# A bias product in every middle head, and scores issued one chunk ahead, in an eight-core attention and experts kernel

## The chip, the cores and the metric

The kernel runs on the 8 cores of one Trainium2 chip. Every core runs the same program on its own half of one batch element: 512 queries against 1024 keys. The metric is the device time of the slowest core in microseconds (us), and the times shown are medians of several runs.

## The reference, cut to what matters

```python
def _rpe_bias(T, w1, b1, w2, b2):
    rel = sign(pos_i - pos_j) * log1p(|pos_i - pos_j|)
    return transpose(relu(rel[..., None] * w1[0] + b1) @ w2 + b2, (2, 0, 1))

def attention(x, ...):                       # x (4, 1024, 128), 16 heads of 8
    q, k, v = split(layernorm(x) @ w_qkv + b_qkv)
    scores = q @ k.T / sqrt(8) + _rpe_bias(...)
    return softmax(scores) @ v @ w_out + b_out

def experts(x, ...):                         # 8 experts, hidden 256, the two best by router logits
    out = sum_e gate_e * ((silu(x @ w_gate[e]) * (x @ w_up[e])) @ w_down[e])

x = x + attention(layernorm(x), ...)
x = x + experts(layernorm(x), ...)
```

The bias of a score depends on the difference of the two positions only, so one row of 1536 numbers per head holds it.

## The kernel before, in words

**Start.** Normalise, project, split queries and keys into three bf16 planes each, and compute the bias rows of all heads (stored to HBM and read back skewed, as a table `tab` of 128 x 1408 for each head).

**Attention.** A head u has 4 maximum steps and 8 chunks k of 128 keys; a step is g = 8u + k, 128 in all. A maximum step (`score_max`, L892) multiplies one tile of 128 queries by all 1024 keys; VectorE adds `tab` and takes the row maximum (`take_max`, L673). When a head's four maxima are there, GpSimd splits them into two bf16 numbers (`split_maxima`, L416 and L418), TensorE turns them (`transpose_shift`, L940), and ScalarE copies them into two rows of the head's queries (`copy_shift`, L525), so that the score product subtracts them. A chunk's scores (`score_exp`, L910) go to one of two PSUM banks, ScalarE writes their exponential to one of 13 buffers (L548), and the exponential of the bias is multiplied in from a second table `etab` (made by ScalarE in two pieces per head, `make_etab`, L521). Who multiplies is written per chunk in a pattern: M is GpSimd (L427), D is VectorE (L699), and P is TensorE, which adds the bias itself to the scores by an fp32 product with the identity (L915), from rows loaded for that chunk (`load_chunk_bias`, L306). P needs no multiplication. Head 0 and head 15 have patterns of their own without P; even heads between have MDMPDMDM and odd heads MDMMDMDM.

**Order.** TensorE's order is written out by hand. It goes in rounds of four chunks: four scores with the maximum steps that fall to them (one behind each even chunk, for a later head), a head's transposes of shifts behind chunk 6, the transposed outputs of an earlier head behind chunk 2 (`transpose_head`, L945), and then the product with the values (`values_product`, L932) of four chunks that are six steps back. The two score banks are used in turns, and the transposes of shifts take a turn too: a turn waits until the user two turns back has been read by ScalarE (`wait_bank`). So a score waits for the exponential two chunks back. ScalarE's order is by hand as well: behind the exponential of chunk 0 the copy of an older head's outputs (`copy_ot`, L531), behind that of chunk 3 and of chunk 7 a piece of a later head's `etab`, behind that of chunk 4, in heads 6 to 13, a copy of experts' weights (L509), and behind that of chunk 6 the copy of the shifts. GpSimd does its multiplications in order of chunks and the split behind chunk 2. SyncE issues all loads in one queue: for each head a table, queries and keys, a chunk's bias where the pattern has a P, and in heads 2 to 7 a half of the experts' weights.

**End.** Outputs are normalised, projected and added; a second layer norm, the router, and the eight experts follow (gate and up products, sigmoid on ScalarE, products on VectorE, down product).

Of the kernel before, what the change touches and what calls it, by code (L numbers as in the profile page):

```python
# [18 lines left out]
HEADS, DH = 16, 8  # L19
# [5 lines left out]
KC = SEQ // P  # L25
# [5 lines left out]
TABW = NREL - P  # L31
# [3 lines left out]
STEPS = HEADS * KC  # L35
# [6 lines left out]
BEHIND = 1  # L42


OT_COPY_AT, NORM_AT, SHIFT_AT = 0, 2, 6
PROBS = 13
ETABS = 3
IDLE, IDLE2, IDLE3 = 13, 15, 1
GROUP = 4
EXP_AT, EXP_COLS = (7, 3), TABW // 2  # L50
WEIGHTS_AT, WEIGHTS_FROM = 4, 6
WEIGHTS_LOADED, TAIL_LOADED = {2: (0, 0), 3: (1, 0), 4: (0, 1), 5: (1, 1), 6: (2, 0), 7: (2, 1)}, 8
W_PIECES = 4
# [5 lines left out]


FIRST_BY = "MMMDDDMM"
BIAS_BY = ("MDMPDMDM", "MDMMDMDM")
P_AT = BIAS_BY[0].index("P")
LAST_BY = "DDDDDDDD"


def pattern(h):

    return FIRST_BY if h == 0 else LAST_BY if h == HEADS - 1 else BIAS_BY[h % 2]


def by(g):

    return pattern(g // KC)[g % KC]


def done_before(kind, g):

    return sum(by(i) == kind for i in range(g))
# [7 lines left out]
def chunk_bias_before(h):  # L87

    return sum(has_chunk_bias(i) for i in range(h))


def max_steps_at(g):

    start = QT + AHEAD + g
    ahead = [start] if 0 <= g and start < 2 * QT else [(g - PHASE) // 2 + LEAD] if g >= 0 and g % 2 == PHASE else []
    if start >= 2 * QT:
        ahead = [a for a in ahead if a >= 2 * QT]
    return [a for a in ahead if a < MAX_STEPS]
# [6 lines left out]
def turn_of(g):  # L105

    return g + 1 + min(HEADS - 1, (g - SHIFT_AT - 1) // KC + 1)


def shift_turn(h):  # L110

    return 0 if h == 0 else turn_of((h - 1) * KC + SHIFT_AT) + 1


def build(nc, x_keys, x_queries, rpe_pack, w_pack, row_pack, w_last, w_gate, w_up, w_down, out):
# [4 lines left out]
    with ExitStack() as ctx:  # L120
# [173 lines left out]
        def loads(h):  # L294

            return h // 4 if h % 4 < 2 else h // 4 + 1
# [17 lines left out]
        with nc.Block() as block:  # L314
# [155 lines left out]
            def _(act):  # L470
# [34 lines left out]
                def copy_weights(piece):  # L505

                    i, cols = piece % 2, slice(piece // 2 * W_COLS, (piece // 2 + 1) * W_COLS)
                    act.wait_ge(w_loaded[i], (piece // W_PIECES + 1) * 16)
                    nc.scalar.copy(w_high[i][:, cols], w_raw[i][:, cols]).then_inc(w_high_ready, 1)  # L509
# [3 lines left out]
                def make_etab(h, part):  # L513

                    if part == 0:
                        act.wait_ge(tab_loaded[h % 2], (h // 2 + 1) * 16)
                        if h >= ETABS:
                            act.wait_ge(pool_multiplied, done_before("M", (h - ETABS + 1) * KC))
                            act.wait_ge(dve_multiplied, done_before("D", (h - ETABS + 1) * KC))
                    cols = slice(part * EXP_COLS, (part + 1) * EXP_COLS)  # L520
                    nc.scalar.activation(etab[h % ETABS][:, cols], tab[h % 2][:, cols], ACT.Exp).then_inc(etab_made, 1)  # L521

                def copy_shift(h):
                    act.wait_ge(shift_in_ps, h + 1)
                    nc.scalar.copy(qst[h % 4][SHIFT_AT_ROW:KROWS, :], shift_ps[shift_turn(h) % 2]).then_inc(shift_copied, 1)  # L525

                def copy_ot(h):
                    act.wait_ge(pv_done, (h + 1) * KC)
                    if h >= 2:
                        act.wait_ge(norm_in_ps, h - 1)  # L530
                    nc.scalar.copy(ot_sb[h % 2][:, :], ot_ps[h % 2]).then_inc(ot_copied, 1)  # L531
# [9 lines left out]
                make_etab(1, 0)  # L541
                for g in range(STEPS + OT_COPY_AT + 1):
                    u, k = g // KC, g % KC
                    if g < STEPS:
                        act.wait_ge(exp_scores, g + 1)
                        if g >= PROBS:
                            act.wait_ge(pv_done, g - PROBS + 1)
                        nc.scalar.activation(prob[g % PROBS][:, :], exp_ps[turn_of(g) % 2], ACT.Exp).then_inc(exp_done, 1)  # L548
                    if k == SHIFT_AT and u + 1 < HEADS:
                        copy_shift(u + 1)  # L550
                    if k == OT_COPY_AT and u >= 2:
                        copy_ot(u - 2)
                    if k == EXP_AT[0] and u + 2 < HEADS:
                        make_etab(u + 2, 0)
                    if k == EXP_AT[1] and u + 1 < HEADS:
                        make_etab(u + 1, 1)
                    if k == WEIGHTS_AT and 0 <= u - WEIGHTS_FROM < 2 * W_PIECES:
                        copy_weights(u - WEIGHTS_FROM)

# [259 lines left out]
            def _(pe):  # L819
# [60 lines left out]
                def score_max(a):  # L880
                    u, q = a // QT, a % QT
                    if q == 0:
                        pe.wait_ge(cleared, min(u + 1, 4))
                        if u < 2:
                            pe.wait_ge(picked, 3 * (u + 1))
                            pe.wait_ge(q_full_ready, 1)
                        else:
                            pe.wait_ge(qk_loaded[u % 4], loads(u) * HEAD_LOADS)
                    if a >= 2:
                        pe.wait_ge(max_done, a - 1)  # L890
                    for c in range(2):
                        last = nc.tensor.matmul(max_ps[a % 2][:, c * 512:(c + 1) * 512],  # L892
                                                qst[u % 4][0:ROWS, q * P:(q + 1) * P],
                                                kst[u % 4][0:ROWS, c * 512:(c + 1) * 512], start=True, stop=True)
                    last.then_inc(max_scores, 1)
# [4 lines left out]
                def wait_bank(turn):  # L900

                    if turn >= 2:
                        pe.wait_ge(*users[turn - 2])

                def score_exp(g):
                    u, k = g // KC, g % KC
                    if k == 0:
                        pe.wait_ge(shift_copied, u + 1)
                    wait_bank(turn_of(g))
                    last = nc.tensor.matmul(exp_ps[turn_of(g) % 2], kst[u % 4][0:KROWS, k * P:(k + 1) * P],  # L910
                                            qst[u % 4][0:KROWS, :], start=True, stop=by(g) != "P")
                    if by(g) == "P":
                        n = chunk_bias_before(u)
                        pe.wait_ge(chunk_loaded[n % 2], (n // 2 + 1) * 16)
                        last = nc.tensor.matmul(exp_ps[turn_of(g) % 2], ident[:, :], chunk_bias[n % 2][:, :],  # L915
                                                start=False, stop=True)
                    last.then_inc(exp_scores, 1)
# [18 lines left out]
                def transpose_shift(h):  # L936
                    wait_bank(shift_turn(h))
                    pe.wait_ge(shifts_ready, h + 1)
                    for q in range(QT):
                        last = nc.tensor.transpose(shift_ps[shift_turn(h) % 2][:, q * P:(q + 1) * P], shifts[:, q, :], identb[:, :])  # L940
                    last.then_inc(shift_in_ps, 1)

                def transpose_head(h):
                    pe.wait_ge(ot_copied, h + 1)
                    nc.tensor.transpose(norm_ps[h % 2], ot_sb[h % 2][:, :], ident[:, :]).then_inc(norm_in_ps, 1)  # L945
# [29 lines left out]
                for a in range(QT, QT + AHEAD):  # L975
                    score_max(a)
                transpose_shift(0)
                for base in range(0, STEPS + GROUP, GROUP):
                    for g in range(base, base + GROUP):
                        u, k = g // KC, g % KC  # L980
                        if g < STEPS:
                            score_exp(g)
                        for a in max_steps_at(g):
                            score_max(a)
                        if k == SHIFT_AT and u + 1 < HEADS:
                            transpose_shift(u + 1)
                        if k == NORM_AT and u >= 2:
                            transpose_head(u - 2)
                    for g in range(base - LAG, base - LAG + GROUP):
                        if g >= 0:  # L990
                            values_product(g)
# [138 lines left out]
```

## Time and profile before

| | us |
|---|---|
| median of 3 runs (lowest to highest) | 218.37 (217.33 to 219.25) |
| the profiled execution, its own time | 218.43 |
| its span on the slowest core, core 7 | 216.6 |
| spans of the eight cores | 208.4 to 216.6 |

The profiled execution is the one that all rows below come from. Its time is 1.83 us above the span of its slowest core, and 0.06 us above the median of the runs. Times in the rows are counted from the start of a core's span, and each core has its own trace. PE is TensorE, PEld its weight load, DVE VectorE, ACT ScalarE, POOL GpSimd. The granted clock of TensorE is 1.00 at 2.4 GHz and 0.50 at 1.2 GHz.

### The profile page before, as it was taken

To read this page: it belongs to the slowest core of one execution; us is meant where nothing else is said; L and a number is where in the kernel's file an instruction comes from. 1 tells how busy PE (TensorE), PEld (TensorE's weight loads), DVE (VectorE), ACT (ScalarE), POOL (GpSimd) and SP (SyncE) were. 2 spreads that over 40 slices of the span, in tenths; PEclk is the share of its full clock that TensorE was granted. 3 is DMA by queue.
4 is the path that set the end of the run, shared out by engine and by line. 5 is a ranking of instruction groups with operands and counts; after the bars stand their busy time and mean duration, and the time that the engine had idled before them with its cause. 6 is when DMAs were issued, how large, how long until landed. Compare 5 with 4: busy or idle time off the path is not lost.

```text
span 216.6 us, 4858 instructions; the slowest of 8 cores (208.4 to 216.6 us)
## 1 busy us (share of the span) xinstructions
PE 194.4 (90%) x1748; PEld 114.1 (53%) x1748; DVE 176.5 (81%) x371; ACT 130.0 (60%) x239; POOL 135.6 (63%) x156
## 2 busy tenths in 40 slices
PE   6677997999999999999999999996999898999993
PEld 6443552244454444435444443542458786888983
DVE  6872768996999999999799999998272658788885
ACT  2114555676899798898998998996553122322320
POOL 8540402786989989999899999999505276300000
PEclk9955797556999999999999999999557999999999
DMA  6408334426368748828852454600000000000001
GB/s 141 121 18 224 125 149 149 144 72 197 85 201 248 213 160 271 242 78 277 223 185 88 154 149 148 143 6 0 3 0 3 0 0 0 3 0 2 0 3 48
DMA packets 8258, 23.15 MB, mean 107 GB/s; under 512 B 1034, under 2 KB 2618, under 8 KB 8234
## 3 DMA queue, kind: packets, MB, share of 16 engines
q1 hardware_dynamic: 8090, 22.60, 35.9%
q10 hardware_dynamic: 144, 0.23, 0.5%
q8 instruction: 14, 0.23, 0.4%
q14 instruction: 10, 0.08, 0.2%
HBM read 21.29 MB, written 1.54 MB: 105 GB/s over the span
## 4 chain that ended last, share of the span: by engine, by line
PE 55%; ACT 16%; POOL 10%; issue 9%; DVE 7%; ACTq 0%; POOLq 0%; DVEq 0%
ACT prob L548 10%; PE ps L910 9%; PE ps L932 9%; POOL prob L427 7%; PE ps L892 7%; PE ps L1052 6%; PE ps L1039 3%; PE ps L831 3%; PE ps L1041 3%; PE ps L1040 3%; PE ps L853 3%; ACT tables L521 3%; PE ps L940 2%; PE ps L847 2%; PE ps L825 1%
## 5 line engine op out<-in xcount | busy, mean ns | idle before, releaser
L427 POOL TENSOR_TENSOR prob<-prob,tables 128x512 f32<-128x512 f32 x68 | 99.5, 1487 | 10.3 <-ACT prob L548 9.8
L673 DVE CUSTOM_DVE_ANT_0 ps<-ps,tables 128x1024 f32<-128x1024 f32 x64 | 77.6, 1233 | 8.4 <-PE ps L892 7.1
L548 ACT ACTIVATE prob<-ps 128x512 f32<-128x512 f32 x128 | 73.2, 601 | 17.5 <-PE ps L910 8.7
L910 PE MATMUL ps<-qst,kst 98*128 98x512 bf16 x128 | 53.5, 430 | 4.1 <-ACT prob L548 1.7
L699 DVE TENSOR_TENSOR prob<-prob,tables 128x512 f32<-128x512 f32 x53 | 44.8, 852 | 5.9 <-ACT prob L548 5.9
L892 PE MATMUL ps<-kst,qst 72*128 72x512 bf16 x128 | 41.3, 408 | 1.7 <-DVE row_max L673 1.0
L932 PE MATMUL ps<-prob,vall 128*32 128x128 f32 x1024 | 39.1, 299 | 0.0
L932 PEld LDWEIGHTS ps<-prob,vall 128*32 128x32 f32 x1024 | 29.0, 119 | 13.5 <-POOL prob L427 6.1
L910 PEld LDWEIGHTS ps<-qst,kst 98*128 98x128 bf16 x128 | 12.5, 100 | 37.0 <-ACT prob L548 23.0
L521 ACT ACTIVATE tables<-tables 128x704 f32<-128x704 f32 x32 | 24.9, 782 | 0.0
L572 ACT ACTIVATE prob<-ps 128x512 f32<-128x512 f32 x16 | 9.6, 598 | 24.5 <-PE ps L1041 22.8
L892 PEld LDWEIGHTS ps<-kst,qst 72*128 72x128 bf16 x128 | 12.9, 104 | 12.2 <-issue 4.4
L1052 PEld LDWEIGHTS ps<-w_raw,tables 128*128 128x128 f32 x128 | 16.4, 191 | 1.7 <-DVE tables L809 0.6
L1052 PE MATMUL ps<-w_raw,tables 128*128 128x128 f32 x128 | 16.6, 275 | 0.4 <-DVE tables L809 0.4
L805 DVE TENSOR_TENSOR prob<-ps,prob 128x512 f32<-128x512 f32 x16 | 11.0, 689 | 6.8 <-ACT prob L572 6.8
L1039 PE MATMUL ps<-yt_high,w_high 128*128 128x512 f32 x30 | 13.0, 434 | 0.8 <-DVE tables L809 0.8
L416 POOL CAST shifts<-row_max 128x4 bf16<-128x4 f32 x16 | 6.8, 427 | 10.2 <-DVE row_max L673 9.8
L525 ACT COPY qst<-ps 2x512 bf16<-2x512 bf16 x16 | 9.3, 578 | 6.1 <-PE ps L940 5.6
L437 POOL TENSOR_TENSOR w_low<-w_raw,w_high 128x256 fp32r<-128x256 f32 x16 | 11.2, 732 | 2.5 <-DVE yt_low L761 2.5
L809 DVE TENSOR_TENSOR tables<-ps,prob 128x512 f32<-128x512 f32 x16 | 11.1, 692 | 1.2
L1041 PE MATMUL ps<-yt_high,w_low 128*128 128x512 f32 x30 | 11.8, 394 | 0.0
L1040 PE MATMUL ps<-yt_low,w_high 128*128 128x512 f32 x30 | 11.8, 393 | 0.0
(133 smaller groups left out, 201.0 us busy)
## 6 DMA issues: line engine op xcount, KB each, us to landing
tables<-bias_rows SPq DMA_DIRECT2D x16, 704.0 KB, 5.8
kst<-k_planes SPq DMA_DIRECT2D x14, 144.0 KB
rest<-bias_rows SPq DMA_DIRECT2D x7, 256.0 KB, 5.4
w_raw<-w_gate SPq DMA_DIRECT2D x2, 512.0 KB, 6.0
w_raw<-w_up SPq DMA_DIRECT2D x2, 512.0 KB, 6.6
w_raw<-w_down SPq DMA_DIRECT2D x2, 512.0 KB, 7.1
qst<-q_planes SPq DMA_DIRECT2D x42, 24.0 KB
k_planes<-kp SPq DMA_DIRECT2D x1, 768.0 KB, 3.5
```

The source lines that it names most:

```text
L427: pool.tensor_tensor(prob[g % PROBS][:, :], prob[g % PROBS][:, :], etab[u % ETABS][:, k * P:k * P + QUERIES], ALU.mult).then_inc(pool_mult ...
L521: nc.scalar.activation(etab[h % ETABS][:, cols], tab[h % 2][:, cols], ACT.Exp).then_inc(etab_made, 1)
L548: nc.scalar.activation(prob[g % PROBS][:, :], exp_ps[turn_of(g) % 2], ACT.Exp).then_inc(exp_done, 1)
L673: nc.vector.tensor_tensor_reduce(out=max_ps[a % 2], in0=max_ps[a % 2], in1=tab[u % 2][:, q * P:q * P + SEQ], scale=1.0, scalar=-3.0e38, op ...
L699: nc.vector.tensor_tensor(prob[g % PROBS][:, :], prob[g % PROBS][:, :], etab[u % ETABS][:, k * P:k * P + QUERIES], ALU.mult)\
L892: last = nc.tensor.matmul(max_ps[a % 2][:, c * 512:(c + 1) * 512], qst[u % 4][0:ROWS, q * P:(q + 1) * P], kst[u % 4][0:ROWS, c * 512:(c + ...
L910: last = nc.tensor.matmul(exp_ps[turn_of(g) % 2], kst[u % 4][0:KROWS, k * P:(k + 1) * P], qst[u % 4][0:KROWS, :], start=True, stop=by(g) ! ...
L932: last = nc.tensor.matmul(ot_ps[u % 2][VW * j:VW * j + VW, :], vall[:, k, u, :], prob[g % PROBS][:, j * P:(j + 1) * P], start=k == 0, stop ...
L1039: nc.tensor.matmul(gu_ps[c][i], w_high[i][:, cols], yt_high[:, :], start=True, stop=False)
L1040: nc.tensor.matmul(gu_ps[c][i], w_high[i][:, cols], yt_low[:, :], start=False, stop=False)
L1041: last = nc.tensor.matmul(gu_ps[c][i], w_low[i][:, cols], yt_high[:, :], start=False, stop=True)
L1052: last = nc.tensor.matmul(down_ps[(2 * e + part) % 4][:, q % 2 * P:(q % 2 + 1) * P], hidden[e % HB][c][:, q * P:(q + 1) * P], w_raw[2][:, ...
```

## The change

Four edits. The odd middle heads get the pattern of the even ones, so that all of heads 1 to 14 have a P at chunk 3, in place of an M in seven of them. TensorE's rounds are moved by one chunk: the first score of the next four is issued ahead of the values' product, with the steps that go with it. The transposes of shifts move from behind chunk 6 to behind chunk 5, and so does ScalarE's copy of them. ScalarE makes the first piece of a table behind the exponential of chunk 0 (of the next head, instead of chunk 7 for the head after that), ahead of the copy of outputs, and the second piece ahead of the exponential of chunk 3 instead of behind it.

```diff
-OT_COPY_AT, NORM_AT, SHIFT_AT = 0, 2, 6
+OT_COPY_AT, NORM_AT, SHIFT_AT = 0, 2, 5
...
-EXP_AT, EXP_COLS = (7, 3), TABW // 2
+EXP_AT, EXP_COLS = (0, 3), TABW // 2
...
-BIAS_BY = ("MDMPDMDM", "MDMMDMDM")
+BIAS_BY = ("MDMPDMDM", "MDMPDMDM")
...
                     u, k = g // KC, g % KC
+                    if k == EXP_AT[1] and 0 <= u < HEADS - 1:
+                        make_etab(u + 1, 1)
                     if g < STEPS:
                         act.wait_ge(exp_scores, g + 1)
...
                     if k == SHIFT_AT and u + 1 < HEADS:
                         copy_shift(u + 1)
+                    if k == EXP_AT[0] and 1 <= u < HEADS - 1:
+                        make_etab(u + 1, 0)
                     if k == OT_COPY_AT and u >= 2:
                         copy_ot(u - 2)
-                    if k == EXP_AT[0] and u + 2 < HEADS:
-                        make_etab(u + 2, 0)
-                    if k == EXP_AT[1] and u + 1 < HEADS:
-                        make_etab(u + 1, 1)
...
                 transpose_shift(0)
+                def score(g):
+
+                    u, k = g // KC, g % KC
+                    if g < STEPS:
+                        score_exp(g)
+                    for a in max_steps_at(g):
+                        score_max(a)
+                    if k == SHIFT_AT and u + 1 < HEADS:
+                        transpose_shift(u + 1)
+                    if k == NORM_AT and u >= 2:
+                        transpose_head(u - 2)
+
+                score(0)
                 for base in range(0, STEPS + GROUP, GROUP):
-                    for g in range(base, base + GROUP):
-                        u, k = g // KC, g % KC
-                        if g < STEPS:
-                            score_exp(g)
-                        for a in max_steps_at(g):
-                            score_max(a)
-                        if k == SHIFT_AT and u + 1 < HEADS:
-                            transpose_shift(u + 1)
-                        if k == NORM_AT and u >= 2:
-                            transpose_head(u - 2)
+                    for g in range(base + 1, base + GROUP + 1):
+                        score(g)
                     for g in range(base - LAG, base - LAG + GROUP):
                         if g >= 0:
                             values_product(g)
```

## Rows read from the trace of the kernel before

**Rows 1.** Span and mean granted clock of three of the eight cores.
```profile
core 3: 208.4 us, clock 0.950
core 4: 216.3 us, clock 0.912
core 7: 216.6 us, clock 0.896
```
**Rows 2.** Windows of core 7: length, busy us of each engine, granted clock, DMA.
```profile
100.00:140.00 40.00, 38.02 (x457) 18.15 (x459) 37.70 (x71) 36.07 (x70) 38.65 (x35) 1.00 0.57 174
```
**Rows 3.** Values' products and bias products on PE, core 7: start, length.
```profile
57.30 1.08 PE L932 MATMUL ps<-prob,vall 128*32 128x128 f32 x32
...
132.39 1.08 PE L932 MATMUL ps<-prob,vall 128*32 128x128 f32 x32
136.30 1.08 PE L932 MATMUL ps<-prob,vall 128*32 128x128 f32 x32
139.52 1.08 PE L932 MATMUL ps<-prob,vall 128*32 128x128 f32 x32
143.43 1.08 PE L932 MATMUL ps<-prob,vall 128*32 128x128 f32 x32
146.51 1.02 PE L915 MATMUL ps<-rest,ident 128*128 128x512 f32 x2
147.46 1.08 PE L932 MATMUL ps<-prob,vall 128*32 128x128 f32 x32
```
**Rows 4.** Timeline of core 7, the round of chunks 4 to 7 of one head.
```profile
103.26 0.39 PE L910 MATMUL ps<-qst,kst 98*128 98x512 bf16 x1
103.48 0.60 PE L892 MATMUL ps<-kst,qst 72*128 72x512 bf16 x2
103.69 0.60 ACT L548 ACTIVATE prob<-ps 128x512 f32<-128x512 f32 x1
104.18 0.61 ACT L509 CAST w_high<-w_raw 128x512 fp32r<-128x512 f32 x1
104.33 0.10 PEld L910 LDWEIGHTS ps<-qst,kst 98*128 98x128 bf16 x1 [0.53 <-ACT prob L548]
105.39 0.38 PE L940 MATMUL ps<-identb,shifts 128*2 128x128 bf16 x4 [0.23 <-ACT prob L548]
105.81 0.58 ACT L525 COPY qst<-ps 2x512 bf16<-2x512 bf16 x1
106.15 1.08 PE L932 MATMUL ps<-prob,vall 128*32 128x128 f32 x32
107.16 0.39 PE L910 MATMUL ps<-qst,kst 98*128 98x512 bf16 x1
```
**Rows 5.** GpSimd's multiplications in 60 to 145 us, core 7.
```profile
L427 POOL TENSOR_TENSOR prob<-prob,tables 128x512 f32<-128x512 f32 x51 | 75.8, 1514 | 2.9 <-ACT prob L548 2.5
```
**Rows 6.** Windows of core 7, the early stage at half clock.
```profile
40.00:50.00 10.00, 10.00 (x68) 3.97 (x67) 8.83 (x13) 6.68 (x12) 7.15 (x10) 0.50 0.45 122
```
**Rows 7.** Timeline of core 7: the last split of maxima and its transposes.
```profile
150.79 0.65 POOL L418 TENSOR_TENSOR shifts<-row_max,shifts 128x4 bf16<-128x4 f32 x1
...
151.58 0.58 PE L940 MATMUL ps<-identb,shifts 128*2 128x128 bf16 x4 [1.63 <-POOL shifts L418]
```
**Rows 8.** Values' products of core 4, first and last of the final five.
```profile
148.83 1.08 PE L932 MATMUL ps<-prob,vall 128*32 128x128 f32 x32
...
160.84 1.52 PE L932 MATMUL ps<-prob,vall 128*32 128x128 f32 x48
```
**Rows 9.** The product of core 3 that answers to core 4's at 148.83.
```profile
143.82 1.08 PE L932 MATMUL ps<-prob,vall 128*32 128x128 f32 x32
```
**Rows 10.** Windows late in the span, core 7.
```profile
155.00:160.00 5.00, 4.64 (x39) 1.92 (x37) 2.77 (x6) 2.94 (x6) 0.00 (x0) 0.50 0.00 0
```
**Rows 11.** A window later in the span, core 4.
```profile
175.00:180.00 5.00, 4.70 (x14) 3.46 (x14) 2.65 (x17) 1.07 (x3) 0.81 (x3) 0.66 0.00 0
```
**Rows 12.** Waits of core 4 for tables, 40 to 150 us: total, times, longest.
```profile
DVE ps L673 <- DMA tables<-bias_rows: 5.3, 4, 1.8
```

## The prediction

> **What bounds the kernel now.** I read the spans of the cores first, because the time is that of the slowest [rows 1]. Core 7 needs 216.6 us at a mean clock of 0.896, core 3 only 208.4 us at 0.950: some of the time is a clock that falls on some cores and not on others. Then the windows. In 100 to 140 us, at full clock, PE is busy 38.02 of 40 us, POOL 38.65, DVE 37.70 and ACT 36.07 [rows 2]. Four engines are nearly full, so shares don't say which one sets the pace.
>
> The pace is in the starts of the values' products [rows 3]. From 57.30 to 147.46 lie 12 heads: 90.16 us, 7.51 us a head. Two heads are four rounds, and between 132.39 and 147.46 they take 3.91, 3.22, 3.91 and 4.03 us. The reader is to see that the times repeat, and ask what adds up to them.
>
> It is a chain between PE and ACT, and one round shows its links [rows 4]. A score issued at 103.26 lets its exponential start at 103.69 (0.43 later), that takes 0.60, and at 104.33 the score two chunks on may load: 1.07 us from a score to the next one in the same bank. I call this a **link**. Other terms: a score product takes 0.22 of PE (103.26 to 103.48), a maximum step twice that, 0.44, a gap of 0.10 lies ahead of the values, whose product takes 1.01 (106.15 to 107.16); the bias product takes 0.85, which is 146.51 to 147.46 less the gap [rows 3]. ACT starts its next instruction about 0.50 after an exponential (103.69 to 104.18), and 0.60 after a copy of the shifts.
>
> Check of the method on the kernel before. A round of chunks 0 to 3 without P is a link to chunk 2, that score, its maximum step, chunk 3's score and the values: 1.07 + 0.22 + 0.44 + 0.22 + 0.10 + 1.01 = 3.06, against 3.22 (the transposed outputs stand in it too). With P, 0.85 more than the 3.22: 4.07, against 4.03. The round of chunks 4 to 7: the exponential of chunk 4 at 0.43, weights' copy 0.50 behind it, two exponentials 0.50 apart, the last done at 0.43 + 1.50 + 0.60 = 2.53, score 7 at 2.57, then 0.22 + 0.10 + 1.01: 3.90, against 3.91. So from head 6 the chain alone gives the pace, and POOL, though it looks full, merely keeps up.
>
> **The change, part by part.**
>
> **TensorE's rounds.** After it, a round X holds chunks 5, 6, 7 and the next head's 0, a round Y holds 1 to 4. In X the first score is chunk 5; the transposes of shifts take the other bank's turn at once; chunk 6 must wait for the exponential of 5 (one link, 1.07, in which PE has only 0.22 and the transposes to do); chunk 7 has the turn that the shifts' copy frees; chunk 0 must wait for the exponential of 6 (a second link). Then come 0.22, the maximum step behind chunk 0 with 0.44, the gap 0.10 and the values 1.01: 1.07 x 2 + 1.77 = 3.91, plus 0.03 because the exponential of 6 stands behind the copy on ACT (0.43 + 0.50 + 0.60 = 1.53, where the link alone has 1.50): 3.94. In Y chunk 3 waits for the exponential of 1 (one link), then 0.22, the bias 0.85, chunk 4's 0.22, its maximum step 0.44, 0.10 and 1.01: 3.91. A head is then 7.85 us in place of 7.51, and 12 heads cost 12 x 0.34 = **+4.1 us**. The score that is issued ahead of the values lets ACT work during them, but that ACT time is not what is late: the fourth score has to wait for a link first, and the values wait behind it in PE's order. Bounds: 7.51 unchanged (0) if the second link in X is hidden in some way, 7.95 (+5.3) if ACT's copy follows the exponential by 0.60 and not 0.50.
>
> **The bias product** is seven times 0.85 on PE, in the sum above. On POOL it takes away seven multiplications of 1.51 [rows 5], 0.76 a head: POOL's 38.65 of 40 us is 7.26 a head now and would be 6.5, under 7.85. DVE's 37.70 of 40 is 7.08 a head and stays. Neither is on the path any more, so this gains nothing in the steady stage.
>
> **In the start** PE is busy 10.00 of 10 us at a granted clock of 0.50 [rows 6], and head 1 lies there. Its new bias product costs twice 0.85 = 1.7 at that clock, and the score and maximum step that go ahead of the values another 0.2: **+1.9**; from 0.85 (if the clock has risen by then) to 2.2.
>
> **At the end of attention** the old kernel waits: the split of the last maxima ends at 151.44, and PE has sat 1.63 us for it [rows 7]. On core 4, at full clock, the final products run from 148.83 to 160.84, 12.0 us [rows 8]. After the change, without maximum steps and with POOL ahead: X is 3.94 less 0.44 = 3.50; Y of head 15, without P, shift and maxima, 1.07 + 0.50 (chunk 4 behind the exponential of 2) + 0.22 + 0.10 + 1.01 = 2.90; the last X, with three scores and no shift, 1.07 + 0.22 + 0.10 + 1.01 = 2.40; then 1.3 as now. 10.1, so **-1.9**, from -1.2 to -2.3 (VectorE's eight multiplications of the last head may be late).
>
> **ACT's tables and copies.** A piece of a table behind chunk 0 falls into the values' product: between the exponential's issue and the next score's exponential lie 0.22 + 0.44 + 0.10 + 1.01 = 1.77 us, for one piece (0.78) and the copy of outputs (0.27). The second piece stands ahead of chunk 3's exponential, where ACT waits for the bias product anyway. The weights' copy falls under the values after chunk 4. All cost 0; without their cover, up to 1 us a head. The piece at chunk 0 waits for multiplications two heads back, which are long done; behind it queue the copy of outputs and chunk 1's exponential.
>
> **The split of maxima.** PE now asks for it 0.22 into X. POOL can start the multiplication of chunk 2 about 1.65 into Y, 1.51 long, and the two parts of the split then take 0.6 to 0.9: done 3.8 to 4.1 into Y, asked for at 4.13. ACT can't copy before 0.93 into X anyway, so 0.25 more is free. I take 0; behind it queue all scores, and a late POOL costs its lateness, at worst the 1.6 seen [rows 7], in single heads.
>
> **Loads.** Seven more of 256 KB in SP's queue, each ahead of a half of the weights in heads 2 to 7 and of the next table. Core 4 waits 5.3 us in four waits for tables now [rows 12], and reaches its product at 148.83 where core 7 has it at 147.46: they cost 1.4 us there. Afterwards a table may be late by about 2 us before PE waits, as DVE has 0.7 us a head to spare, so I take 0; the bounds are -1.4 (the old waits vanish) and +2.8 (three times the old cost).
>
> **The clock.** From the 147.46 product core 7 runs 69.1 us to its end, and from the same product core 4 runs 67.5 (148.83 on), core 3 64.6 (143.82 on) [rows 1, 3, 8, 9]. Core 7 has a stretch at 0.50 right after PE's wait [rows 10], core 4 one later, about the second layer norm [rows 11], core 3 none. So an early fall costs 4.5 us and a late one 2.9. The wait before the early fall shrinks, PE's sparse last rounds stay. I take the late one for the slowest core.
>
> **Sum.** Core 7's product at 147.46 comes 1.9 + 4.1 later, 153.46. The rest is 64.6 - 1.9 + 2.9 = 65.6. Span 219.1; with the 1.83 around it, **220.9 us**, 1.1% over the profiled 218.43, which agrees with the median of 218.37. With the early fall it is 222.5. The tables' waits don't matter to this sum, as core 4 comes to the same pace.
>
> **The rivals.**
>
> **POOL's relief sets the pace (faster).** POOL is the fullest engine, and the bias product takes 0.76 us a head from it. The section "Identifying the Most-Contended Engine" of the Trainium skill's page "Perfetto Trace Analysis" says that the engine with the highest occupancy is the one to improve first; by that rule this change gains. For the mechanism speaks that POOL idles 2.9 us before 75.8 us of multiplications [rows 5]. Against it speaks that the chain gives 3.91 and 4.03 without POOL. If PE's link in X were hidden, DVE's 7.08 would be next, say 7.15 a head: 12 x -0.36 = -4.3, start +0.9, end -1.9, and core 7's 212.1 without a fall becomes 206.8; with the late fall and 1.83, 211.5; with half of this, 216. It decides as soon as a new head takes under 7.4 us.
>
> **No core's clock falls.** 220.9 less 2.9: 218.0, no change.
>
> **The second link costs half.** At 7.68 a head, 2.0 less: 218.9.
>
> **Tables late.** At three times the old cost, 2.8 more: 223.7, from the point where a table lands over 2 us after its first use is due.
>
> **How the numbers follow.** Within 1% is about what a measurement of this kernel can tell from no change: 216.2 to 220.6. Chances: the forecast 0.55 (219.5 to 222.7; of it 0.15 under 220.6, 0.40 over), POOL's relief 0.14, no fall 0.12, half a link 0.09, tables 0.10. Faster 0.14; the same 0.15 + 0.12 + 0.09 = 0.36; slower 0.40 + 0.10 = 0.50. The range leaves out the relief's better half and tables' worse half: 216.0 to 223.3.
>
> **What would show it.** Right: values' products 3.9 us apart round after round, ACT's exponential of chunk 5 as what PE waits for at chunk 6, that of 6 at chunk 0, POOL with idle time of half a microsecond a head and more, no wait of 1.6 us in head 14. Wrong: a head under 7.6 us; POOL still full; waits of PE for the split in each head; a slowest core whose clock never falls.

## The result, and the profile after

The changed kernel takes 224.38 us (median of 4 runs, 223.25 to 226.07), the kernel before on the same chip 218.34. The ratio is 1.025 with a 95% interval of 1.015 to 1.035. It is slower, and by more than the forecast of 220.9 us and its range allowed. Ratios and intervals are taken over the runs in which neither half of the chip (four cores) was slowed, and none is given for e1, e5 and e10, which have one such run each. The profiled execution of after took 223.25 us.

The spans of the cores come first, as in [rows 1]:

```profile
core 0: 221.4 us, clock 0.923
core 1: 215.8 us, clock 0.960
core 3: 215.9 us, clock 0.953
```

Six of the eight cores stand between 215.8 and 217.0 us at a high clock. No core comes near the 208.4 of core 3 before [rows 1]. So even a core with little disturbance has lost some 7.5 us, and the slowest core has a stretch of low clock on top of that.

The pace of an undisturbed core, PE's timeline of core 1 of after, two rounds (start, length, instruction, idle time before it and what ended it):

```profile
88.45 1.08 PE L932 MATMUL ps<-prob,vall 128*32 128x128 f32 x32
89.47 0.39 PE L910 MATMUL ps<-qst,kst 98*128 98x512 bf16 x1
...
90.55 0.39 PE L910 MATMUL ps<-qst,kst 98*128 98x512 bf16 x1 [0.38 <-ACT prob L550]
...
91.21 0.38 PE L910 MATMUL ps<-qst,kst 98*128 98x512 bf16 x1
91.86 0.38 PE L910 MATMUL ps<-qst,kst 98*128 98x512 bf16 x1 [0.27 <-ACT prob L550]
...
92.60 1.08 PE L932 MATMUL ps<-prob,vall 128*32 128x128 f32 x32
...
94.92 1.02 PE L915 MATMUL ps<-rest,ident 128*128 128x512 f32 x2
...
96.53 0.53 PE L932 MATMUL ps<-prob,vall 128*32 128x128 f32 x12
```

From values to values the round X takes 4.15 us (88.45 to 92.60) and Y 3.93 (92.60 to 96.53); this repeats to the hundredth. A head takes 8.07 us, where it took 7.51 [rows 3] and 7.85 was forecast. In X the first link, 89.47 to 90.55, is 1.08, as forecast. The second, 90.55 to 91.86, is 1.31, where the forecast had 1.10. ACT's timeline in the same round shows why:

```profile
89.89 0.60 ACT L550 ACTIVATE prob<-ps 128x512 f32<-128x512 f32 x1 [0.39 <-PE ps L910]
90.52 0.58 ACT L525 COPY qst<-ps 2x512 bf16<-2x512 bf16 x1
91.12 1.75 ACT L550 ACTIVATE prob<-ps 128x512 f32<-128x512 f32 x3
92.77 0.79 ACT L521 ACTIVATE tables<-tables 128x704 f32<-128x704 f32 x1
93.45 0.26 ACT L531 COPY ot_sb<-ps 128x128 f32<-128x128 f32 x1
```

The copy of the shifts begins 0.63 after the exponential of chunk 5, and the exponential of chunk 6 another 0.60 later. Score 6 went out at 90.55, so without the copy its exponential could have begun 0.42 later, at 90.97; it begins at 91.12. The piece of a table and the copy of outputs start at 92.77 and 93.45, under the values, and cost nothing, as forecast.

POOL was relieved. These are its multiplications on core 1 in 60 to 145 us (count, then busy us and mean ns, then idle us before them):

```profile
L427 POOL TENSOR_TENSOR prob<-prob,tables 128x512 f32<-128x512 f32 x43 | 60.7, 1433 | 14.8 <-ACT prob L550 14.8
```

Before there were 51 of them, 75.8 us busy with 2.9 idle [rows 5]. Fifteen microseconds came free on the engine that had looked fullest, and the kernel got slower.

The slowest core, 0, has something of its own: a table that comes late, and then a low clock. Its timeline, and its windows (length, busy us of PE, PEld, DVE, ACT and POOL, granted clock, DMA):

```profile
100.88 1.23 DVE L673 CUSTOM_DVE_ANT_0 ps<-ps,tables 128x1024 f32<-128x1024 f32 x1 [2.46 <-DMA tables<-bias_rows]
...
102.23 0.60 PE L892 MATMUL ps<-kst,qst 72*128 72x512 bf16 x2 [0.80 <-DVE row_max L673]
...
102.76 1.94 PE L932 MATMUL ps<-prob,vall 128*32 128x128 f32 x32
```
```profile
97.50:100.00 2.50, 2.12 (x41) 1.25 (x40) 0.92 (x5) 2.08 (x5) 1.15 (x4) 1.00 0.69 122
100.00:102.50 2.50, 1.43 (x7) 0.37 (x5) 1.62 (x3) 2.42 (x5) 2.04 (x2) 1.00 1.02 285
102.50:105.00 2.50, 2.50 (x35) 1.51 (x34) 2.50 (x4) 0.50 (x2) 2.02 (x2) 0.54 0.96 283
```

DVE waits 2.46 us for a table. PE waits for DVE's maximum and is busy only 1.43 of 2.5 us. The next window is at a granted clock of 0.54, and the values' product there takes 1.94 in place of 1.08. The table's wait and the fall together cost this core 2.4 us: its 24 rounds up to the product at 156.12 take 98.81 us, those of core 1 take 96.44.

### The profile page after: what moved, and what is told of

The parts are those of the page before. It is cut to its first block, busy times and chain, and to the rows that moved or that the text cites. A ratio compares the mean times of both kernels' runs of the same rounds, so it can differ in the third digit from the quotient of the medians.

```text
span 221.4 us, 4879 instructions; the slowest of 8 cores (215.8 to 221.4 us)
## 1 busy us (share of the span) xinstructions
PE 194.8 (88%) x1762; PEld 113.9 (51%) x1762; DVE 180.7 (82%) x371; ACT 132.4 (60%) x239; POOL 124.2 (56%) x149
## 4 chain that ended last, share of the span: by engine, by line
PE 63%; DVE 12%; ACT 10%; DMA 8%; issue 6%; POOL 1%; DVEq 0%; ACTq 0%
PE ps L932 13%; PE ps L910 12%; PE ps L892 10%; PE ps L1057 6%; ACT prob L550 5%; DMA tables<-bias_rows 5%; PE ps L915 4%; PE ps L1044 3%; PE ps L1046 3%; PE ps L1045 3%; DMA xk<-x_keys 2%; ACT qst L525 2%; DVE ps L673 2%; PE ps L831 2%; PE ps L847 2%
## 5 line engine op out<-in xcount | busy, mean ns | idle before, releaser
L427 POOL TENSOR_TENSOR prob<-prob,tables 128x512 f32<-128x512 f32 x61 | 85.3, 1417 | 28.7 <-ACT prob L550 28.5
L550 ACT ACTIVATE prob<-ps 128x512 f32<-128x512 f32 x128 | 71.6, 596 | 24.9 <-PE ps L910 19.8
L910 PE MATMUL ps<-qst,kst 98*128 98x512 bf16 x128 | 50.8, 423 | 10.3 <-ACT prob L550 9.2
L699 DVE TENSOR_TENSOR prob<-prob,tables 128x512 f32<-128x512 f32 x53 | 47.7, 906 | 3.5 <-ACT prob L550 3.5
L932 PE MATMUL ps<-prob,vall 128*32 128x128 f32 x1024 | 37.1, 289 | 0.0
L932 PEld LDWEIGHTS ps<-prob,vall 128*32 128x32 f32 x1024 | 27.6, 114 | 14.0 <-issue 11.9
L910 PEld LDWEIGHTS ps<-qst,kst 98*128 98x128 bf16 x128 | 11.4, 99 | 40.5 <-ACT prob L550 18.6
L572 ACT ACTIVATE prob<-ps 128x512 f32<-128x512 f32 x16 | 9.6, 597 | 24.5 <-PE ps L1046 22.8
L915 PE MATMUL ps<-rest,ident 128*128 128x512 f32 x28 | 14.8, 609 | 0.0
L416 POOL CAST shifts<-row_max 128x4 bf16<-128x4 f32 x16 | 8.7, 542 | 10.3 <-DVE row_max L673 9.2
```

What stands on the lines that cost most here:

```text
L427: pool.tensor_tensor(prob[g % PROBS][:, :], prob[g % PROBS][:, :], etab[u % ETABS][:, k * P:k * P + QUERIES], ALU.mult).then_inc(pool_mult ...
L699: nc.vector.tensor_tensor(prob[g % PROBS][:, :], prob[g % PROBS][:, :], etab[u % ETABS][:, k * P:k * P + QUERIES], ALU.mult)\
L932: last = nc.tensor.matmul(ot_ps[u % 2][VW * j:VW * j + VW, :], vall[:, k, u, :], prob[g % PROBS][:, j * P:(j + 1) * P], start=k == 0, stop ...
```

## The experiments

The theory: PE's and ACT's chain of links sets the pace, so the bias product and the second link in X lie on the path. Its rival: the extra loads, late tables and the clock make the loss. Below, "least core" is the least span of the eight cores, as a median over all runs of a kernel: 207.4 to 209.4 us for the kernel before, in four sets of runs, and 215.9 for the changed one.

**1. The bias product alone** (e1), **and everything but it** (e2).

e1 makes this edit in the kernel before; e2 takes it back in the changed kernel:

```diff
-BIAS_BY = ("MDMPDMDM", "MDMMDMDM")
+BIAS_BY = ("MDMPDMDM", "MDMPDMDM")
```

> Before, with the bias product in all middle heads and nothing else moved. Links theory (the pace is the chain of scores and exponentials, with the bias's 0.85 us on PE added to it): rounds with a P 4.03 us, rounds of chunks 4 to 7 at 3.91 with weights' copies and about 3.58 without; a head 7.6 to 7.9 in place of 7.51, and 1.7 more in head 1 at half clock; 222 to 224 us. Load theory (the fullest engine, POOL, sets the pace, and the bias product takes 0.76 us a head from it): a head 7.1 to 7.3, 214 to 216.

Measured: 223.35 us (4 runs, 218.41 to 223.53; the kernel before 218.67), least core 211.8 against 207.7. The rounds are 3.55 and 4.08 in heads without weights' copies, 3.90 and 4.04 with them. The times scatter too much to say what the product costs; the rounds and the least core do, and they are what the links say. The loads theory's gain did not come.

> The changed kernel with the old patterns (no P in odd heads), order of rounds, shifts and tables as changed. Links: X rounds stay at 4.14 us, Y rounds of odd heads fall from 3.93 to about 3.34, those of even heads stay; a head 7.75 on average in place of 8.07, so about 3.5 us less than the changed kernel, 219.5 to 221.5. If the bias product and its loads are the whole loss: as the kernel before, 218.4.

Measured: 218.49 us, ratio 1.009 (1.002 to 1.016). X takes 4.15 in all heads, Y 3.92 with the product and 3.46 without. Without it Y is 0.46 shorter, not 0.85, because the exponentials then end later than PE's work. So of 5.9 us between e2 and after, the rounds explain seven times 0.46, 3.2; the other 2.7 are not split by a run. In the profile of e2 no core's clock falls in attention.

**2. The new order alone** (e4: PE's new loop, as in the change's diff, on the kernel before, and nothing else), **and the shift's old place** (e3, on the changed kernel).

```diff
-OT_COPY_AT, NORM_AT, SHIFT_AT = 0, 2, 5
+OT_COPY_AT, NORM_AT, SHIFT_AT = 0, 2, 6
```

> Before, with only the order of TensorE's rounds changed (the first score of the next four ahead of the values); shifts behind 6, tables and patterns as before. Links: X 3.95, Y 3.34 without P and 3.91 with P; a head 7.6 on average against 7.51, so 0 to 1.5 us more, 218.4 to 220. If scoring ahead of the values is a gain by itself, since ACT then works during the values: a head under 7.4, 216 or less.

Measured: 218.38 us, ratio 0.999 (0.995 to 1.003). X takes 4.01 (4.20 where it meets weights' copies), Y 3.92 with the product, 3.33 or 3.60 without. The order costs 0.2 us a head (12 heads take 92.5 to 92.8 us, before 90.1 to 90.2 on six cores), and the least core goes from 207.7 to 212.6 us; yet the slowest core stays where it was (least to slowest core, by their medians: 4.0 us, before 9.1). In the profiles the end behind these heads takes 63.3 to 65.0 us, before 64.5 to 69.2.

> The changed kernel with the shifts' transposes and copy back behind chunk 6. Links: chunk 6 no longer waits for the exponential of 5 straight behind it, the first link in X overlaps chunk 6 and its maximum step; X 3.95 us in place of 4.14, 2.4 us less in all, 221 to 222.5. If the place of the shifts doesn't matter: X stays at 4.14 and the time at 224.

Measured: 221.78 us, ratio 1.009 (1.004 to 1.014). X takes 4.01, Y 3.92. The move of the shift to chunk 5 costs 0.14 a head. Cores 3 and 7 wait 2.7 and 2.8 us for tables and fall near 102 us, so the fall isn't tied to that move.

**3. Rounds of two chunks** (e5 on the kernel before, with the loop's end kept where it was, and e6 on the changed one), to put the values under the exponentials.

```diff
-GROUP = 4
+GROUP = 2
```

> The kernel before with rounds of two chunks instead of four: one score, its exponential, its successor in the other bank, then the values. By the links theory (the pace of a head is the chain score, exponential, next score in the same bank, with nothing else for PE to do in it), the values' product now lies under the exponentials, and the head falls from 7.51 us to what PE or the vector engines need, 7.0 to 7.3 us: some 2.5 us less in 12 heads, 216. By the rival (PE's work alone and the loads set the pace) nothing changes: 218.5, heads of 7.5.

> The changed kernel with rounds of two chunks. By the links theory the head falls from 8.07 us to 7.35 to 7.5 us (the bias product of all heads stays): 7 to 8 us less in the heads, 216 to 219, unless late tables take a clock fall in the middle. If the excess comes from the loads and not from the links: heads still near 8, 224.

Measured: e5 223.74 us (4 runs, 218.56 to 233.01; before 218.34), heads of 7.5 to 7.7 on average on seven of the cores; e6 225.73 us, ratio 1.033 (1.026 to 1.040), heads of 8.05 to 8.11. Both missed what the links had promised; what holds the heads of e5 stays open. PE's timeline of e6, core 0:

```profile
86.72 0.64 PE L932 MATMUL ps<-prob,vall 128*32 128x128 f32 x16
...
88.40 0.65 PE L932 MATMUL ps<-prob,vall 128*32 128x128 f32 x16
88.98 0.39 PE L910 MATMUL ps<-qst,kst 98*128 98x512 bf16 x1
89.21 1.02 PE L915 MATMUL ps<-rest,ident 128*128 128x512 f32 x2
90.07 0.38 PE L910 MATMUL ps<-qst,kst 98*128 98x512 bf16 x1
90.29 0.59 PE L892 MATMUL ps<-kst,qst 72*128 72x512 bf16 x2
90.81 0.64 PE L932 MATMUL ps<-prob,vall 128*32 128x128 f32 x16
...
92.47 0.39 PE L910 MATMUL ps<-qst,kst 98*128 98x512 bf16 x1 [0.34 <-ACT prob L550]
```

The reader is to see a round with no wait in it: from 88.40 each instruction follows the last, and the 2.41 us to 90.81 are PE's own work, 0.86 of it the bias product (89.21 to 90.07). The round with the shift takes 2.41 too (90.81 to 93.22), there with a wait for the exponential. So the links are not a law of their own: once they are covered, PE's work, the product in it, and the shift's round leave a head at 8.05.

**4. The loads** (e8 cuts the added load to an eighth, and so leaves out the rest of that chunk's bias in the odd heads; e9 issues w_down later).

```diff
-            sp.dma_start(chunk_bias[buf][:, :], bass.AP(row.tensor, row.offset, [[1, P], [1, QUERIES]]))\
+            cols = 64 if h % 2 else QUERIES
+            sp.dma_start(chunk_bias[buf][:, 0:cols], bass.AP(row.tensor, row.offset, [[1, P], [1, cols]]))\
...
-WEIGHTS_LOADED, TAIL_LOADED = {2: (0, 0), 3: (1, 0), 4: (0, 1), 5: (1, 1), 6: (2, 0), 7: (2, 1)}, 8
+WEIGHTS_LOADED, TAIL_LOADED = {2: (0, 0), 3: (1, 0), 4: (0, 1), 5: (1, 1), 10: (2, 0), 12: (2, 1)}, 8
```

> The changed kernel with the added loads of the odd heads' bias cut to an eighth (64 of 512 columns; the rest of these heads' bias is stale, so that part of the computation is left out). If the added loads make the tables land late and the clock fall near 100 us: no wait for a table of 2 us or more on any core, no fall there, rounds still 4.15 and 3.93, 218 to 221. If the fall has another cause: falls as in the changed kernel, 224.

> The changed kernel with the two halves of w_down's load issued at heads 10 and 12 instead of 6 and 7. If it is the crowding of loads near 95 us that makes a table late there: no fall at 100 to 107 us, rounds unchanged, 219 to 222. If the order of the loads doesn't matter: 224, with a fall on one or two cores.

Measured: e8 223.34 us, ratio 1.023 (1.016 to 1.030); e9 223.44 us, ratio 1.020 (1.009 to 1.031). The rounds are 4.15 and 3.92 in both. In e8, core 2 still waits 2.7 us for one table, and its clock is 0.50 from 102.5 to 105:

```profile
DVE ps L674 <- DMA tables<-bias_rows: 2.7, 1, 2.7
```

In e9's profile no table is later than 1.9 us and no clock falls in the middle, but the time is not lower by more than its interval. So the bytes of the added loads are not what costs 6 us. The place of w_down may take away this one fall; one profile of eight cores doesn't prove it, and e13 and e15 below, with the same place, show falls at other times.

**5. A short bias product.** Its operands go from 32 to 16 bits, so that the kernel leaves out the lower 16 bits of each bias value that it adds this way; the loads stay: on the kernel before (e10), on the changed one (e11), on e1 (e12), and on e1 with w_down late (e13).

```diff
-   ... ident[:, :], chunk_bias[n % 2][:, :],
+   ... identb[:, :], chunk_bias[n % 2][:, :].bitcast(BF16)[:, 1::2],
```

> The kernel before; the bias product (in every second head) reads the upper 16 bits of each bias value, against the 16-bit identity, so that part of the computation is cut to 8 bits. The product should take about a score's 0.22 us instead of 0.85. If the product's length is part of the path of its round: rounds of 4.03 become 3.4 to 3.55, 0.25 to 0.3 us less a head on average, 215 to 216. If POOL or DVE, both about nine tenths busy or more, set the pace: rounds lengthen elsewhere by as much and the time stays at 218.5.

> The changed kernel with the same short bias product, now in all heads; its loads stay as they are. If the product's length costs the time: the round that holds it falls from 3.93 us to 3.45 (the round without the product took 3.47), the other stays at 4.15, a head takes 7.6, and 12 heads give back 5.5 us: 218 to 219 with the fall of the clock near 100 us on some core still there. If the loads or the engines' sharing cost it: 3.9 and 224.

Measured for e11: 220.43 us (4 runs), ratio 1.017 (1.006 to 1.027), least core 210.8 against 215.9. PE's products on core 1 of e11:

```profile
66.94 1.08 PE L932 MATMUL ps<-prob,vall 128*32 128x128 f32 x32
69.25 0.39 PE L915 MATMUL ps<-rest,identb 128*128 128x512 bf16 x1
70.41 0.86 PE L932 MATMUL ps<-prob,vall 128*32 128x128 f32 x24
```

Y takes 3.47 (66.94 to 70.41), what e2 has without any product (3.46 to 3.47); X stays at 4.15. This is the cleanest answer of the study: the same loads, the same order, only PE's time in the product shortened, and the least core gives back 5.1 us. The slowest core gives back 4, as cores 2 and 6 still fall near 100 us after waits of 3.2 and 2.3 us for a table.

Measured for e10: 220.34 us (4 runs, 218.02 to 221.75; before 218.63), no gain. The round with the product falls to 3.40, as expected, but 12 heads still take 7.5 us each on core 1, where the clock stays high. Where the gain goes, PE's waits on core 1 in 60 to 145 us (total, times, longest):

```profile
PE ps L940 <- POOL shifts L418: 4.1, 6, 1.3
PE ps L940 <- ACT prob L548: 0.9, 5, 0.2
```

In every second head PE now waits for POOL's split of the maxima, 4.1 us in 11 heads. POOL's multiplications there are 51, with 3.7 us of idle time, as in [rows 5]. The rival was right here: with one more M in every second head, POOL holds the heads at some 7.5 us.

> The kernel before with the bias product in all heads and nothing else of the change, and the product short. If the product's length alone made all heads cost more: rounds of 3.55 and 4.08 become 3.55 and 3.4, heads 6.95 to 7.3 instead of 7.63 to 7.94, 3 to 5 us below the kernel before (213 to 215), less 2 if a late table lets the clock fall. If POOL's relief buys nothing: no better than the short product in every second head.

> The one before it, and w_down's halves loaded at heads 10 and 12 instead of 6 and 7. If the crowd of loads near 95 us makes tables late once the heads are shorter: fewer waits for tables and no fall of the clock there, 1 to 2.5 us faster than the one before it. If not, the same within 1%.

Measured: e12 217.48 us, ratio 0.988 (0.982 to 0.994); e13 215.54 us, 0.990 (0.982 to 0.997). Their heads take 7.36 us with weights' copies (3.91 and 3.45) and 7.06 without; the least cores are 206.4 and 205.5. Both are faster than the kernel before. On core 0 of e12 PE has no wait for the split in 60 to 140 us, and POOL sits idle for 9.0 us ahead of its multiplications:

```profile
L427 POOL TENSOR_TENSOR prob<-prob,tables 128x512 f32<-128x512 f32 x45 | 62.4, 1406 | 9.0 <-ACT prob L548 8.8
```

So POOL's relief is worth some 0.2 us a head, once the product that buys it is cheap: 12 heads take 87.58 us on this core, and 89.87 on core 1 of e10. The intervals of e12 and e13 overlap; whether late w_down is worth anything is not settled.

**6. The second link, and the order again** (e14 shortens the shift's copy from head 5 on, and so leaves out the new shift in most columns; e15 is the changed kernel with the short product, the shift behind chunk 6 and late w_down).

```diff
-  nc.scalar.copy(qst[h % 4][SHIFT_AT_ROW:KROWS, :], shift_ps[...])
+  cols = slice(0, QUERIES if h < 5 else 64)
+  nc.scalar.copy(qst[h % 4][SHIFT_AT_ROW:KROWS, cols], shift_ps[...][:, cols])
```

> The changed kernel with the shift's copy cut from 512 to 64 columns from head 5 on (the other columns of the shift keep an older head's values, so that part of the computation is left out). If the round of 4.15 us is paced by ScalarE's exponential, copy, exponential one after another: the copy falls from 0.58 us to 0.2 to 0.3, that round to about 3.85, the other stays at 3.93, some 3 us less in the heads, 221. If PE's own work or the bank's order paces it: 4.15 and 224.

Measured: 223.03 us, ratio 1.016 (1.003 to 1.030). X falls from 4.15 to 4.00 in the heads with the short copy, not to 3.85. ACT on core 2:

```profile
88.60 0.60 ACT L551 ACTIVATE prob<-ps 128x512 f32<-128x512 f32 x1 [0.40 <-PE ps L911]
89.22 0.20 ACT L526 COPY qst<-ps 2x64 bf16<-2x64 bf16 x1
89.68 1.75 ACT L551 ACTIVATE prob<-ps 128x512 f32<-128x512 f32 x3 [0.26 <-PE ps L911]
```

The copy takes 0.20 in place of 0.58, and the next exponential now waits 0.26 for its score: ACT is no longer late, and two plain links are left. So the copy costs X 0.15, exactly the 0.15 read off the timeline above (91.12 less 90.97). The forecast had 0.03 for it, so it makes 0.12 of the 0.21 by which X missed; the other 0.09 is there without the copy (4.00 against 3.91) and stays unexplained. My expectation took more off the path than the copy had put on it. Core 0 of this kernel waits 4.0 us for a table and falls from 102.5 on: 220.3 us, where core 2 has 213.2.

> The changed kernel with the short bias product, the shift's transposes after chunk 6 again and w_down's halves at heads 10 and 12. Rounds of 4.01 and 3.47, heads of 7.48. If the new order of PE is worth something at the start and the end: 1 to 2 us below the kernel with the same product, the same loads and the old order (215.5 there against 218.6 before), 213.5 to 214.5. If it only costs in the heads without weights (7.48 against 7.1 to 7.4): 216 to 218.

Measured: 215.67 us, ratio 0.983 (0.974 to 0.992); e13 has 215.54. X takes 4.01, Y 3.59. Heads are 0.24 longer than those of e13 where weights are copied and 0.54 elsewhere, the least core is 209.1 against 205.5, and the time is the same: the slowest cores lie nearer to the least one (by 4.8 us against 8.2, from the medians). The end is only 0.4 shorter (63.3 to 63.7 on undisturbed cores); the rest goes with fewer late tables and falls in the one profile of each, which argues for a cause and doesn't show it. e13 and e15 are the fastest kernels here, 1 to 2% below the kernel before, without the lower 16 bits of the bias in their products.

## Why the prediction was wrong

**The direction and the pace-setter were right.** Slower by over 1% had a half of the chance. The chain explains the rounds: the first link, the product and Y came as forecast (1.08, 0.86, 3.93 for 3.91).

**The rounds were 2.2 us too low; the term that was mis-sized is X's second link.** It took 1.31 where the sum had 1.10, and so X took 4.15, not 3.94. The forecast let ACT start the copy 0.50 behind an exponential, a figure read off another pair of instructions (an exponential and the weights' copy [rows 4]). Here it was 0.63; that explains 0.12 of the 0.21, and e14 shows that the other 0.09 is there when the copy is no longer in the way; its cause stays open. The text held the larger gap as a bound (7.95 a head); even that was passed, as a head took 8.07. Over 24 rounds core 1 takes 96.44 us where 12 x 7.85 = 94.2 was forecast; it would be 0.4 more, had the last Y a maximum step (it takes 3.49).

**The start, +1.9, did not come on the slowest core.** Its product that answers to 57.30 [rows 3] starts at 57.31. The rows of after show a clock that rises sooner: core 0 has a mean of 0.60 in 40 to 50 us, core 1 of 0.66, where core 7 had 0.50 [rows 6]. Core 3, whose clock had risen early in the kernel before too (0.61 in that stretch), was later by 1.4 (55.12; before 53.75). So the price shows where the clock rose early in both kernels. What failed is that this stretch stays at 0.50; why the clock rose sooner, no run shows.

**The loads were taken at nothing, and the fall in the middle was in no case at all.** A late table and the fall behind it cost core 0 2.4 us. "Tables late" had 2.8 us and a tenth of the chance, and its 223.7 came nearest to the measured time, but it priced the wait and not the clock after it. The bias product's own load was priced nowhere: on core 2 of after PE waits 0.77 us for it at 103.93 us, and that round takes 4.96; on core 5 of e12 one such wait takes 2.5 us, and no profile with the old pattern has one.

What brings the falls of the clock stays open. With the old pattern e5 has one (one core, at 85 us) and e10 has them on five cores between 70 and 125 us, four of which wait for no table but up to 1.4 us at a time for POOL's split; before, e2 and e4 have none until attention nears its end. With the new pattern after, e1, e3, e8, e11, e12 and e14 have them between 85 and 110 us, e13 and e15, with w_down late, between 75 and 98, and e6 and e9 none. Nor does every late table bring one: core 1 of e13 waits 3.2 us for a table, and its clock stays at 1.00. That it is the bytes of the load is not shown, and e8 speaks against it.

**The end was near in sum, in part by chance.** From the product at 152.60 core 1 needs 63.2 us to its end, core 3 before needed 64.6 [rows 1, 9]: -1.4, in the bounds given (-1.9 was forecast). The round of head 14 took 4.08 and not 3.50, as PE still waited 0.60 for the split, and the three products after it came in the forecast 2.90, 2.41 and 1.29 us. The slowest core's fall came early, at 160 us, where the forecast had taken the late one. The early one had been priced at 4.5 us and cost 2.1 here, so the core's 65.3 us to the end stand near the forecast of 65.6.

**The sum again**, from 220.9: -1.9 for the start, +2.2 for the rounds, +2.4 for the late table and the fall, -0.3 for the end make 223.3; the profiled execution took 223.25. The median of the runs is 1.1 higher, for which no profile speaks.

**The rivals.** That POOL's relief sets the pace was false for this change: POOL idles 14.8 us and a head got longer. Its relief alone (e1) took the least core from 207.7 to 211.8 us, as what was bought for POOL was paid by PE on the chain; with the short product (e12 against e10) it is worth some 0.2 us a head. The Trainium skill, "Perfetto Trace Analysis", section "Identifying the Most-Contended Engine", says to improve first the engine with the highest occupancy. By these runs that pays in e12 and not in e1. No fall, and half a second link, were both false.

## What to carry to other kernels

Moving work from a full engine to another pays only if the other's price is off the path, so price it in the round where it lands: 0.86 us of PE there cost 0.46 a round, and 16-bit operands took all of that back with the order and the loads unchanged, at the price of the bias's lower 16 bits. Take the gap between two instructions of one engine from that very pair. When a wait of 2 us can be followed by a lower clock, forecast both, and for each core, since the slowest core decides. Such a fall is a range, though, and not a term: waits of 2.5 to 3.2 us brought one on some cores here and not on others.

## What the runs showed that I had not expected

The 32-bit bias product takes 0.86 us of PE (89.21 to 90.07 in e6); with 16-bit operands, read from every second 16-bit word of the same tile, the next instruction, the values with a gap of 0.10 ahead of them [rows 4], starts 0.32 after the product does (100.01 to 100.33 on core 1 of e10), so it costs PE what a score costs, 0.22.

The spread between least and slowest core is itself something that an edit moves: from the medians of the two, 7.1 to 9.3 us before (in four sets of runs), 6.4 after (215.9 and 222.3), 3.9 in e2. Two kernels of one time, e13 and e15, differ by 3.6 us on the least core.
